# Two banks more for the first pair's first product, and new orders on five engines, in a gated cross-attention and sparse feed-forward layer

## The edit

In the first pair, steps 2 and 3 of the first product go to the two banks of the down product, `ffn_ps`, which tile 1's attention has used before; steps 4 and 5 then wait for the masks of steps 1 and 2, and the later ones, as before, for that of step m - 2. The first down product of the pair waits for the fourth mask. The block maxima get two buffers. Products, copies and fillers are the same in number; their orders on GpSimd, ScalarE, VectorE and TensorE are new, in the prologue, the first pair and the loop. The core of the diff (the rest of the first pair and the loops are orders of the same kind):

```diff
@@ -137,7 +137,7 @@
...
-        blk_max = sb("blk_max", [P, GW // BLK])
+        blk_max = sb("blk_max", [P, 2, GW // BLK])
...
@@ -214,6 +214,10 @@
 
         def t_ps(t):
             return in_ps[t % 2]
+
+        def HT_bank(m):
+
+            return ffn_ps[m - 2] if m in (2, 3) else HT_ps[m % 2]
 
 
         s_x = [sem("x0_in"), sem("x1_in"), sem("x23_in"), sem("xrest_in")]
@@ -506,104 +510,101 @@
                 nc.gpsimd.memset(t_parts[:].bitcast(f32), 0.0).then_inc(parts_zeroed, 1)
 
             identity()
+            zero_t()
+            x_rstd_step(0)
             WT_low()
-            x_rstd_step(0)
+            ctx_low(1)
             x_rstd_step(1)
-            ctx_low(1)
-            w1_high(2)
-            w1_high(3)
             up_low(1)
             w1_low(0)
+            w1_low(1)
+            w1_high(2)
             normalise(0, 0)
             normalise(0, 1)
-            w1_low(1)
-            w1_low(2)
             normalise(1, 0)
+            c2_low(0)
             normalise(1, 1)
-            w1_low(3)
-            zero_t()
-            rstd2_step(0)
-            w1_low(4)
             c1_low()
-            c2_low(0)
-            rstd2_step(1)
             mean1(2)
             ctx_low(2)
+            w1_high(3)
+            rstd2_step(0)
+            w2_low(0)
+            rstd2_step(1)
+            rstd1_step(2)
+            w1_low(2)
+            w1_low(3)
+            up_low(2)
+            c2_low(1)
+            w1_low(4)
+            w2_low(1)
             w1_low(5)
             w1_low(6)
-            rstd1_step(2)
-            c2_low(1)
+            normalise(2, 0)
+            normalise(2, 1)
             w1_low(7)
+            c2_low(2)
+            hT_low(0, 0)
+            hT_low(0, 1)
             mean1(3)
-            up_low(2)
             ctx_low(3)
-            w2_low(0)
...
@@ -698,7 +699,7 @@
             def relu(p, s):
                 m = step(p, s)
                 act.wait_ge(HT_done, m + 1)
-                nc.scalar.activation(HT_ps[m % 2][:], HT_ps[m % 2][:], ACT.Relu).then_inc(relu_ready, 1)
+                nc.scalar.activation(HT_bank(m)[:], HT_bank(m)[:], ACT.Relu).then_inc(relu_ready, 1)
 
             def hT_high(p, s):
                 m = step(p, s)
@@ -752,106 +753,106 @@
...
-            WT_high()
+            tanh_table()
             G_high()
             ctx_high(0)
+            WT_high()
             ctx_high(1)
             A0_high()
+            tanh_gates()
             w1_high(0)
             up_high(0)
-            tanh_table()
             v0_high()
-            w1_high(1)
             up_high(1)
             AV_high(1)
+            c1_high()
+            c2_high(0)
+            w1_high(1)
             exps(0, 0)
             exps(0, 1)
             exps(1, 0)
             PT_high(0, 0)
-            tanh_gates()
+            exps(1, 1)
             PT_high(0, 1)
-            exps(1, 1)
+            PT_high(1, 0)
+            w1_high(4)
+            c2_high(1)
+            mean(2)
             ctx_high(2)
-            w1_high(4)
+            PT_high(1, 1)
+            centre(2)
             w1_high(5)
-            PT_high(1, 0)
-            PT_high(1, 1)
-            c2_high(0)
-            c1_high()
+            w2_high(0)
+            w2_high(1)
+            w2_high(2)
+            xfT_high(0)
             w1_high(6)
             w1_high(7)
-            mean(2)
-            xfT_high(0)
+            w1_high(8)
+            xfT_high(1)
             t_high(0)
-            xfT_high(1)
+            AV_high(2)
+            norm1(2)
+            up_high(2)
+            t_high(1)
+            exps(2, 0)
+            exps(2, 1)
+            relu(0, 0)
+            w2_high(3)
+            c2_high(2)
             ctx_high(3)
-            c2_high(1)
-            t_high(1)
-            centre(2)
-            norm1(2)
-            mean(3)
-            AV_high(2)
-            up_high(2)
-            w2_high(0)
-            c2_high(2)
-            relu(0, 0)
-            w2_high(1)
-            w2_high(2)
-            hT_high(0, 0)
-            exps(2, 0)
-            centre(3)
-            exps(2, 1)
-            w1_high(8)
+            w1_high(9)
+            relu(0, 1)
+            w1_high(10)
+            w2_high(4)
             PT_high(2, 0)
             PT_high(2, 1)
-            relu(0, 1)
-            w2_high(3)
             relu(0, 2)
-            w1_high(9)
-            w1_high(10)
+            hT_high(0, 0)
+            c2_high(3)
             hT_high(0, 1)
...
@@ -1011,10 +1012,14 @@
                 w = GROUPS[g][1] * P
                 n = choice(t, g)
                 dve.wait_ge(inter_done, n + 1)
+                if n >= 2:
+
+                    dve.wait_ge(is_max_ready, n - 1)
                 blocks = in_ps[n % 2][:, 0:w].rearrange("p (b i) -> p b i", i=BLK)
-                nc.vector.tensor_reduce(blk_max[:, 0:w // BLK], blocks, AX.X, ALU.max).then_inc(blk_max_ready, 1)
+                maxima = blk_max[:, n % 2, 0:w // BLK]
+                nc.vector.tensor_reduce(maxima, blocks, AX.X, ALU.max).then_inc(blk_max_ready, 1)
                 dve.wait_ge(blk_max_ready, n + 1)
-                nc.vector.tensor_tensor(blocks, blocks, blk_max[:, 0:w // BLK].unsqueeze(2).to_broadcast([P, w // BLK, BLK]),
+                nc.vector.tensor_tensor(blocks, blocks, maxima.unsqueeze(2).to_broadcast([P, w // BLK, BLK]),
                                         ALU.is_equal).then_inc(is_max_ready, 1)
 
             def scan(t, g):
@@ -1038,7 +1043,7 @@
                 dve.wait_ge(relu_ready, m + 1)
                 if m >= 2:
                     dve.wait_ge(hT_lo_ready, m - 1)
-                nc.vector.scalar_tensor_tensor(h[:, m % 2, :], flat(firstT[:, 2 * s:2 * s + 2, :]), 1.0, HT_ps[m % 2][:],
+                nc.vector.scalar_tensor_tensor(h[:, m % 2, :], flat(firstT[:, 2 * s:2 * s + 2, :]), 1.0, HT_bank(m)[:],
                                                ALU.is_equal, ALU.mult).then_inc(h_ready, 1)
 
             def result(t):
...
             xf_step(1)
+            w1_low(8)
+            xfT_low(1)
             t_low(0)
-            xfT_low(1)
+            AV_low(2)
             find_max(0, 0)
             t_low(1)
             scan(0, 0)
-            choose(1, 0)
-            AV_low(2)
-            mask(0, 0)
             row_max(2, 0)
             row_max(2, 1)
+            choose(1, 0)
             inv_sums(2, 0)
+            inv_sums(2, 1)
             choose(0, 1)
-            inv_sums(2, 1)
+            mask(0, 0)
+            mask(0, 1)
             PT_low(2, 0)
             PT_low(2, 1)
-            mask(0, 1)
+            choose(1, 1)
+            w1_low(9)
             x2_step(2)
-            choose(1, 1)
-            xf_step(2)
-            w1_low(8)
-            w1_low(9)
             mask(0, 2)
             mask(0, 3)
+            xf_step(2)
+            w1_low(10)
+            w1_low(11)
             AV_low(3)
...
+                if k in POOL_CHUNKS:
+                    pe.wait_ge(w1_pool_lo_ready, pool_chunks(k))
+                else:
+                    pe.wait_ge(w1_lo_ready, dve_chunks(k))
+
+            def HT_bank_wait(m):
+                if m == 2:
+                    pe.wait_ge(x2_ready, 2)
+                elif m == 3:
+                    pe.wait_ge(xfT_lo_ready, 2)
+                elif m in (4, 5):
+                    pe.wait_ge(h_ready, m - 3)
+                elif m > 5:
+                    pe.wait_ge(h_ready, m - 1)
+
             def HT(p, s):
                 m = step(p, s)
                 if s == 0:
                     pe.wait_ge(xfT_lo_ready, 2 * p + 2)
-                if m >= 2:
-                    pe.wait_ge(h_ready, m - 1)
+                HT_bank_wait(m)
                 for c in range(2):
                     k = 2 * s + c
-                    if p == 0 and k in POOL_CHUNKS:
-                        pe.wait_ge(w1_pool_lo_ready, pool_chunks(k))
-                    elif p == 0:
-                        pe.wait_ge(w1_lo_ready, dve_chunks(k))
-                    ps = HT_ps[m % 2][:, c * W:(c + 1) * W]
+                    if p == 0:
+                        w1_wait(k)
+                    ps = HT_bank(m)[:, c * W:(c + 1) * W]
                     for d in range(ND):
                         ds = slice(d * P, (d + 1) * P)
                         last = three_passes(ps, w1T_hi[:, k, ds], w1T_lo[:, k, ds], xfT[:, p % 2, 0, d, :], xfT[:, p % 2, 1, d, :],
@@ -1349,7 +1370,8 @@
                     pe.wait_ge(w2_lo_ready, 2 * s + 2)
                 if s == 0:
                     if p == 0:
-                        pe.wait_ge(x2_ready, 2)
+
+                        pe.wait_ge(h_ready, 4)
                     else:
                         pe.wait_ge(out_ready, 2 * p)
                     if p == NP - 1:
@@ -1386,62 +1408,62 @@
             G_product()
             keep_busy(3)
             A0()
+            keep_busy(2)
             v0()
             AV(1)
             energy(0)
-            keep_busy(2)
```

(262 more changed lines are left out.)

25 lines of the change are left out of this document (5 added, 20 removed).

## What the kernel has to compute

```python
def xattn(pcd_up, pcd_down, Wq, Wk, Wv, Wskip):      # (16, 64, 512), (16, 64, 128)
    q = jnp.einsum('oc,bcn->bon', Wq, pcd_up)
    k = jnp.einsum('oc,bcm->bom', Wk, pcd_down)
    v = jnp.einsum('oc,bcm->bom', Wv, pcd_down)
    attention = softmax(jnp.einsum('bcn,bcm->bnm', q, k) / sqrt(64), axis=-1)
    return jnp.einsum('oc,bcn->bon', Wskip, pcd_up) + jnp.einsum('bnm,bcm->bcn', attention, v)

def ffn(x, c1_w, c2_w, w1, w2t):                     # 512 -> 1792 -> 512, rank 16, blocks of 32
    xf = x.reshape(-1, 512)
    blk = (xf @ c1_w.T @ c2_w.T).reshape(-1, 56, 32)
    idx = jnp.argmax(blk, axis=-1) + jnp.arange(0, 1792, 32)
    h = relu(jnp.einsum('bkm,bm->bk', w1[idx], xf))
    return jnp.einsum('bk,bkm->bm', h, w2t[idx])

x = x + tanh(g_xattn) * xattn(layernorm(x), ctx, ...)
x = x + tanh(g_ffn) * ffn(layernorm(x), ...)
```

## The kernel as it stood

| | |
|---|---|
| median of 3 runs | 241.94 us (241.7 to 242.92) |
| the profiled execution, its own time | 241.27 us |
| its span in the profile | 239.5 us |
| TensorE busy | 226.4 us, 95% of the span |
| VectorE busy | 168.9 us, 71% |
| ScalarE busy | 118.3 us, 49% |
| GpSimd busy | 116.1 us, 48% |
| chain that ended last | 84% TensorE, 7% VectorE, 2% each for ScalarE, GpSimd and DMA |

### Its profile

One profiled execution on the slowest core, in us unless ns is written; L12 is line 12 of the kernel. 1 busy time (PEld: TensorE's weight loads), 2 busy tenths in 40 slices (PEclk: granted clock), 3 DMA queues, 4 the chain that ended last, 5 costly groups with the idle time before them and its releaser, 6 DMA issues.

```text
span 239.5 us, 3995 instructions
## 1 busy us (share of the span) xinstructions
PE 226.4 (95%) x1452; PEld 198.6 (83%) x1452; DVE 168.9 (71%) x298; ACT 118.3 (49%) x336; POOL 116.1 (48%) x137
## 2 busy tenths in 40 slices
PE   6789889699999999999999999999999999999995
PEld 2555568688899889989998898989988899999994
DVE  2766877679998679898737759997737747971612
ACT  3689469866499361763683224663471121121220
POOL 4779859598849843534355040543254021230420
PEclk9799999999999999999999999999999999999999
DMA  5999912000010101341010001311000003410002
GB/s 188 402 413 411 398 59 45 14 10 22 0 25 22 23 3 28 104 46 23 0 25 11 11 22 25 108 25 25 0 22 15 11 22 110 47 34 14 11 11 88
DMA packets 20931, 17.19 MB, mean 72 GB/s; under 512 B 16176, under 2 KB 16816, under 8 KB 20912
## 3 DMA queue, kind: packets, MB, share of 16 engines
q1 hardware_dynamic: 20480, 16.69, 22.0%
q10 hardware_dynamic: 432, 0.26, 0.4%
HBM read 11.17 MB, written 2.10 MB: 55 GB/s over the span
## 4 chain that ended last, share of the span: by engine, by line
PE 84%; DVE 7%; ACT 2%; POOL 2%; DMA 2%; issue 1%; ACTq 0%
PE ffn L336 10%; PE ffn L338 10%; PE ffn L337 10%; PE HT L336 10%; PE HT L337 10%; PE HT L338 10%; PE att L336 3%; PE att L338 3%; PE att L337 3%; PE att L1270 3%; PE in L1323 2%; DMA WT_raw<-in_WvsT 2%; PE in L1307 2%; PE att L1282 1%; PE att L1287 1%
## 5 line engine op out<-in xcount | busy, mean ns | idle before, releaser
L336 PE MATMUL HT<-xfT,w1T_hi 128*128 128x256 f32 x224 | 62.9, 281 | 0.0
L337 PE MATMUL HT<-xfT,w1T_hi 128*128 128x256 f32 x224 | 62.6, 280 | 0.0
L338 PE MATMUL HT<-xfT,w1T_lo 128*128 128x256 f32 x224 | 62.6, 279 | 0.0
L496 POOL TENSOR_TENSOR hT_lo<-h,hT_hi 128x512 fp32r<-128x512 f32 x28 | 36.2, 1294 | 48.1 <-ACT hT_hi L710 48.1
L336 PE MATMUL ffn<-w_hi,hT_hi 128*128 128x512 f32 (+1 forms) x112 | 43.3, 387 | 0.0
L338 PE MATMUL ffn<-w_hi,hT_lo 128*128 128x512 f32 (+1 forms) x112 | 42.6, 380 | 0.0
L336 PEld LDWEIGHTS HT<-xfT,w1T_hi 128*128 128x128 f32 x224 | 42.1, 188 | 0.6 <-DVE h L1041 0.2
L337 PE MATMUL ffn<-w_lo,hT_hi 128*128 128x512 f32 (+1 forms) x112 | 42.5, 380 | 0.0
L337 PEld LDWEIGHTS HT<-xfT,w1T_hi 128*128 128x128 f32 x224 | 42.0, 188 | 0.6
L338 PEld LDWEIGHTS HT<-xfT,w1T_lo 128*128 128x128 f32 x224 | 42.0, 188 | 0.0
L1026 DVE TENSOR_TENSOR_SCAN first<-doubling,in 128x512 bf16<-128x512 bf16 (+1 forms) x32 | 34.7, 1084 | 0.9
(11 more groups left out here) (180 smaller groups left out, 415.0 us busy)
## 6 DMA issues: line engine op xcount, KB each, us to landing
w_raw<-in_w1T SPq DMA_DIRECT2D x7, 512.0 KB, 7.2
w_raw<-in_w SPq DMA_DIRECT2D x7, 512.0 KB, 14.4
out<-rows SPq DMA_DIRECT2D x7, 256.0 KB, 2.3
rows<-in_x SPq DMA_DIRECT2D x1, 1024.0 KB, 17.9
c_raw<-in_c2T SPq DMA_DIRECT2D x1, 640.0 KB, 8.0
rows<-in_x SPq DMA_DIRECT2D x2, 256.0 KB, 4.1
rows<-in_x SPq DMA_DIRECT2D x1, 512.0 KB, 9.3
firstT<-first SPq DMA_TRANSPOSE x32, 2.3
```

The costliest lines, as they stand in the source:

```text
L336: nc.tensor.matmul(ps, lhs_hi, rhs_hi, start=start, stop=False)
L337: nc.tensor.matmul(ps, lhs_hi, rhs_lo, start=False, stop=False)
L338: return nc.tensor.matmul(ps, lhs_lo, rhs_hi, start=False, stop=stop)
L496: nc.gpsimd.tensor_tensor(hT_lo[:, m % 2, :], h[:, m % 2, :], hT_hi[:, m % 2, :].bitcast(f32), ALU.subtract).then_inc(hT_lo_ready, 1)
```

## Expected

TensorE was taken to bound the kernel from about 48 us on. Gains of 2.0, 1.0, 0.5 and 0.3 us (3.8 us) less 1.0 us of new waits made 2.8 us: 241.94 - 2.8 = 239.1 us, range 237.3 to 241.3.

## Measured

The edit saved 2.7% of the run time.

The kernel takes 235.26 us (median of 4 runs, 234.61 to 236.42) against 241.82 us before: 6.56 us less, ratio 0.9728, 95% interval 0.9677 to 0.9778. The profiled execution took 234.61 us with a span of 232.8 us. Ratios and their intervals leave out slow executions (over 1.5% above the fastest of the same kernel); medians and ranges are of all. The page of the kernel after: its span, busy time, and the chain that ended last.

What follows compares the result with a forecast made beforehand.

Steps and rivals of the forecast that it cites:

- Where the kernel is bound: Loops of the later pairs: TensorE busy all 30.00 us between 120 and 150 us, so they give back almost nothing.
- The three listed waits: TensorE, 42 to 48 us: 2.0 us for tile 2's probabilities, 1.0 us for low-rank parts, 0.5 us for tile 2's v, all going.
- The two extra banks: First pair: steps 2 and 3 wait for no mask, so two steps, about 2.8 us each, run under tile 2's softmax.
- the low-rank wait: TensorE's 1.0 us wait for the low-rank parts, blamed on tile 2's late preparation and expected to go.
- the fillers' new place: Twelve fillers put into the wait ahead of the second turn, expected to win 0.3 us.
- The charge for new waits: 1.0 us lost: GpSimd's successive w1 low halves, step 2 needing chunks 4 and 5, down product waiting for the fourth mask.
- the listed terms: Gains of 2.0, 1.0 and 0.5 us from waits and 0.3 us from fillers, less 1.0 us of new waits.
- The strongest way to the other side: Fourth mask comes 5 us or more after TensorE reaches the down product: about 243.4 us; chance of slower 0.08.

## Looking back

### Why the time fell by more than was forecast

The main cause is that TensorE waits less up to the end of the first pair, and that it loses less time at half clock. The 6.6 us measured (241.82 to 235.26 us) come in these parts. 2.8 us: the first pair's work, from its first product to the next pair's, takes 51.14 us instead of 53.98. 1.5 us: from the first turning matmul of tile 0's normalised rows `xf` to the pair's first product takes 6.19 us instead of 7.73. About 0.7 us: the attention of tiles 0 and 1, ahead of that, is done at 23.90 us instead of 24.64, both at full clock; the 24.64 us are from an execution with the old orders but for one GpSimd instruction. The loops lose 0.1 us. The rest, about 1.6 us, is a difference and is put down to TensorE's clock; up to 0.6 us of it can be operands of tile 0 that came sooner in that execution.

That the clock costs time is shown by itself: with the old orders and nothing but fillers in TensorE's waits, the clock stood at 1.00 in all of 12 executions (once 0.999) and the time fell from 242.56 to 240.36 us, 2.2 us. The new orders keep the clock in part (4 of 8 executions at 1.00, against 0 of 40 before). Executions of like clock give the clock less: 16 of the kernel before with a mean of 0.989 to 0.993 have a median of 241.1 us, three of the kernel after with 0.992 and 0.993 took 234.75, 235.36 and 236.35 us, 5.7 us apart, which leaves 0.8 us. So the clock's part is shown, and its size lies between 0.8 and 2.2 us. TensorE's busy time agrees with the split: it is 226.4 us before, 224.2 us with the old orders at full clock and 224.0 us after, while its idle time is 13.1, 13.5 and 8.8 us.

The rows of the kernel before on which this rests, and two of the kernel after (start, us, instruction, [idle before]):

```profile
9.10 0.34 PE L336 MATMUL in<-ctx_parts,G_hi 128*128 128x128 f32 x1 [1.42 <-POOL ctx_parts L444]
14.66 0.39 PE L336 MATMUL ffn<-xfT 128*128 128x256 f32 x1 [1.14 <-DVE xfT L940]
32.04 0.72 PE L1307 MATMUL in<-xfT,c1T_parts 128*128 128x256 f32 x4
33.73 0.50 PE L1323 MATMUL in<-c2T,t_parts 128*128 128x512 f32 x1 [0.97 <-DVE t_parts L1002]
39.60 0.28 PE L338 MATMUL HT<-xfT,w1T_lo 128*128 128x256 f32 x1
40.39 0.36 PE L336 MATMUL att<-A_parts,up_parts 128*128 128x256 f32 x1 [0.51 <-DVE v_parts L955]
```

```profile
10.02 0.36 PE L340 MATMUL att<-A_parts,up_parts 128*128 128x256 f32 x1 [1.97 <-DVE up_parts L1073]
11.68 0.38 PE L340 MATMUL ffn<-xfT 128*128 128x256 f32 x1
```

Point by point:

- **Where the kernel is bound.** The forecast said that the loops of the later pairs give back nothing. Right: from the next pair's first step to the last matmul it is 148.58 us after and 148.45 us before.
- **The three listed waits.** The forecast took away the 2.0 us ahead of tile 2's probabilities, the 0.5 us ahead of its energies (the attention scores) and the 1.0 us for low-rank parts, all three as coming from tile 2's late preparation. All three are gone. For two of them the reason was right: tile 2's square sum is used at 26.55 us instead of 34.94 us, and its energies start at 32.92 instead of 40.39 us. For the 1.0 us it was wrong: that wait was tile 1's. Its low-rank product ran from 32.04 us, and the product that uses the result stood right behind it in TensorE's order and waited 0.97 us for the copies. It went because the change puts the first step and tile 2's energies between the two.
- **The two extra banks.** The forecast said that two more steps can run under tile 2's softmax since they no longer wait for a mask. Right: with them, the third and fourth steps wait for no mask, and the fifth and sixth for the first and second (in the diff, `h_ready, m - 3`). With all new orders but the old banks, TensorE waited 6.3 us for masks, the half clock behind them made it 4.5 us longer busy in the pair, and the kernel took 245.97 us. What the banks bring in the old order was not tried.
- **The first product's start.** The forecast had 1.0 us from the low-rank wait and 0.3 us from the fillers' new place, 1.3 us; 1.5 us was measured, about 0.3 us of it a product that moved behind the first step. The sum was right, in part by luck: a new wait of 0.53 us for tile 1's `xfT` stands where the 1.0 us went, and the fillers' place gave more, as TensorE's idle time between the two turns fell from 0.57 to 0.07 us.
- **The charge for new waits.** 1.0 us was charged, for GpSimd's low halves and for the fourth mask. Neither cost anything. New waits of 0.47 and 0.42 us came elsewhere, at 68 and 70 us, so the size was right by luck.
- **The pair, mis-sized.** The forecast's terms for the pair make 2.0 + 0.5 - 1.0 = 1.5 us, and 2.8 us were measured, 1.3 us more. Half of that is waits outside its list, which went too: 0.46 us ahead of tile 3's energies at 63.6 us, and two of about 0.1 us. The other half is busy time, which falls from 50.9 to 50.2 us in the pair. A wait costs more than its idle time shows: a matmul of the first product is shown 0.28 us long, though the next starts 0.12 us behind it. From 39.60 to 40.39 us it is 0.79 us, 0.67 more than 0.12, where the row shows 0.51 us idle.
- **Left out: tiles 0 and 1.** The forecast listed only waits from 30 us on. The wait of 1.14 us ahead of tile 1's energies stood in the trace: VectorE made tile 1's low parts behind two row maxima that wait for tile 0's energies; the change puts them first, and no wait stands ahead of tile 1's energies at 11.68 us. Against that, the wait of 1.42 us for tile 1's context, just ahead of tile 0's energies, gave way to one of 1.97 us for tile 0's own operands. With the new orders of tiles 0 and 1 alone, the kernel took 240.41 us against 241.80 us, which is this part and its share of the clock; at full clock it took 238.88 us once, against 239.55 and 239.68 us with the old orders.
- **Left out: the clock.** Here the reasoning failed outright: the forecast put this term at nothing. It summed idle times, as if a wait cost only its own length. In this kernel a wait can also put a few microseconds of matmuls behind it at half clock. In the profiled execution before, TensorE waits 1.42 us up to 9.10 us, and from 10 to 12 us the granted clock is 0.50, with matmuls 0.21 us apart instead of 0.12 us. Over 40 executions of the kernel before, those with a mean clock of 0.989 to 0.993 have a median of 241.1 us (16 of them), those with 0.970 to 0.973 one of 243.7 us (12 of them). The mean of 0.993 of the profiled execution was on the page's clock row as one digit under 9, a 7 in the slice from 6 to 12 us, and was not priced.

On that clock the Trainium skill, "TensorE: Matmul & The Clock Gate" (section "What's actually happening"), says that a hardware block lets either half or all of the clock's pulses through, by how busy TensorE has been recently. The trace agrees: but for microseconds in which it changes, the rows show 0.50 or 1.00, and filling the waits held 1.00. The same section says that the number of slow matmuls differs from run to run of one kernel. That agrees too: the kernel before has mean clocks from 0.970 to 0.993 with no instruction changed.

- **The range.** 237.3 to 241.3 us was built around the listed terms; the pair's missing 1.3 us, tiles 0 and 1 with about 0.7 us and the clock with 0.8 to 2.2 us put the time outside.
- **The strongest way to the other side.** It was that the fourth mask, behind tile 2's residual, makes the down product wait 5 us. It came close and did not happen: that mask ended at 50.20 us, and the down product began at 50.47 us, right behind other work of TensorE.

What is not settled: one wait alone could not be tied to one fall of the clock. With the low part of tile 1's context made earlier in the kernel before, the wait of 1.42 us turned into one of 1.53 us a little later, and the clock held in 2 of 12 executions; the kernel after still has one of 2.0 us at the same place, and its clock held in 4 of 8. With tile 1's low parts put back behind the row maxima, the wait ahead of tile 1's energies was back at 1.6 us, but four executions from 235.43 to 240.16 us do not price it; the one of them at full clock took no longer than the kernel after.

### What to carry to other kernels

Before summing the waits that a new order removes, read the granted clock of the stretches behind them: on a TensorE-bound kernel a wait is paid twice where half-clock stretches follow it, and here that was worth 2.2 us by fillers alone. Count the waits of the prologue too; they lie ahead of all later work, and the loops here gave none of that time back (148.4 to 148.6 us before, after, and with fillers). Ask of each wait which product's copies it waits for: a wait can go by putting other work between two products, with nothing made sooner. An order that runs a bounding engine ahead needs room for its results: with the orders but without two more banks the same change lost time.

### What the runs showed of the hardware

- 27 filler matmuls on the engine that bounds the kernel made it 2.2 us faster (240.36 against 242.56 us), by keeping the granted clock at 0.999 to 1.00 in 12 of 12 executions, where the kernel before never stood above 0.993.
- One kernel's time can spread with the clock: 240.47 to 244.64 us over 40 executions of the kernel before, with medians of 241.1 us at a mean clock of 0.989 to 0.993, 242.6 us at 0.977 to 0.979 and 243.7 us at 0.970 to 0.973.
- Behind waits of like length the clock fell in some executions and held in others: it fell to 0.50 behind 1.42 us in the kernel before and behind 1.9 and 2.0 us with the new orders of tiles 0 and 1 alone, and it stayed at 1.00 behind 2.0 us in the kernel after.
- After the change, the start of tile 0's energies hangs on a transfer: ScalarE's first copy of w1, which is ahead of tile 0's high part in its order, waited for the transfer of w1, and began at 8.00 us in one profile and at 8.86 us in another; the energies began at 10.02 and 10.88 us.
